# Positions of routed pairs found one sequence at a time, and a refinement whose bias and scaling move to other engines

**Profile.** The page is one execution under the profiler, slowest core; times in us unless marked ns, Lnnn a source line. Parts: engine busy times, 40 slices in busy tenths (PEclk is TensorE's granted clock), DMA queues, the critical chain, the costliest instruction groups (busy, mean ns, idle before and its releaser), DMA issues.

```text
span 1473.3 us, 21572 instructions
## 1 busy us (share of the span) xinstructions
PE 1054.7 (72%) x6882; PEld 632.6 (43%) x6882; DVE 1025.2 (70%) x1947; ACT 846.3 (57%) x1308; POOL 509.4 (35%) x604
## 2 busy tenths in 40 slices
PE   4788879698989887754314677448787888853887
PEld 2334445354545443432103455224444666632554
DVE  0676466566576753567664999847988889983897
ACT  1115444444445464453663888717787999981575
POOL 7103132222233232730771000076533544106870
PEclk9759898888999999777566978769897999985999
DMA  4973554727281610990222555477632544315442
GB/s 64 172 101 74 72 105 77 106 55 110 50 137 55 91 42 15 235 300 37 98 101 98 159 187 173 163 237 230 209 118 72 173 144 147 84 58 154 143 140 72
DMA packets 151755, 178.83 MB, mean 121 GB/s; under 512 B 33207, under 2 KB 127826, under 8 KB 151517
## 3 DMA queue, kind: packets, MB, share of 16 engines
q1 hardware_dynamic: 134624, 124.85, 36.4%
q0 software_dynamic: 17024, 52.58, 11.8%
HBM read 100.25 MB, written 76.87 MB: 120 GB/s over the span
## 4 chain that ended last, share of the span: by engine, by line
DVE 17%; ACT 12%; PE 10%; issue 9%; POOL 6%; DMA 4%; SPq 1%; DVEq 0%; POOLq 0%; ACTq 0%
PE exp_ps L2068 4%; ACT ct L1507 3%; POOL xs_dram L1344 3%; ACT ct L1518 2%; DVE state L1905 2%; PE exp_ps L2046 2%; POOL xg L1351 2%; ACT L1519 1%; DMA rb<-L_ffn_integration_weight 1%; DMA rs_dram<-rb 1%; ACT e_xT L1431 1%; SPq L1183 1%; DVE rb L1822 1%; DVE rb L1820 1%; DVE e_xT L1629 1%
## 5 line engine op out<-in xcount | busy, mean ns | idle before, releaser
L543 ACT ACTIVATE probs<-att_ps 128x512 f32<-128x512 f32 x320 | 175.9, 610 | 165.1 <-PE att_ps L783 164.2
L605 DVE TENSOR_REDUCE neg_max<-att_ps 128x1 f32<-128x512 f32 (+3 forms) x448 | 217.1, 533 | 68.2 <-PE att_ps L774 66.5
L773 PE MATMUL att_ps<-k_stack,q_stack 96*128 96x512 bf16 (+3 forms) x512 | 161.6, 357 | 66.8 <-DVE neg_max L605 32.6
L1351 POOL DMA_INDIRECT xg<-rs_dram,pos x64 | 72.5, 1133 | 212.9 <-DMA rs_dram<-rb 180.4
L2068 PE MATMUL exp_ps<-w_top,h_hl 128*128 (+2 forms) x280 | 88.3, 379 | 62.1 <-issue 31.9
L783 PE MATMUL att_ps<-q_stack,k_stack 98*128 98x512 bf16 (+3 forms) x512 | 126.2, 321 | 6.9 <-DMA q_stack<-max_parts 4.7
L2046 PE MATMUL exp_ps<-e_ident,state 128*128 128x128 f32 x400 | 60.7, 305 | 94.4 <-DVE state L1905 34.3
L774 PE MATMUL att_ps<-mask_q,identb 128*128 128x128 bf16 x512 | 125.5, 251 | 0.0
L773 PEld LDWEIGHTS att_ps<-k_stack,q_stack 96*128 96x128 bf16 x512 | 54.2, 108 | 139.4 <-DVE neg_max L605 92.7
L2171 PE MATMUL exp_ps<-e_xT,w 128*128 128x128 f16 x432 | 103.4, 241 | 13.9 <-DVE e_xT L1629 13.7
L450 POOL TENSOR_TENSOR wait_carrier<-wait_carrier 128x1 f32<-128x1 f32 x64 | 12.3, 193 | 291.0 <-ACT probs L543 291.0
(11 more groups left out here) (269 smaller groups left out, 2735.4 us busy)
## 6 DMA issues: line engine op xcount, KB each, us to landing
rs_dram<-rb SPq DMA_DIRECT2D x18, 1024.0 KB, 4.9
parts_dram<-parts SPq DMA_DIRECT2D x48, 256.0 KB, 2.7
q_stack<-parts_dram SPq DMA_DIRECT2D x96, 128.0 KB, 5.7
k_stack<-parts_dram SPq DMA_DIRECT2D x96, 128.0 KB, 8.5
xs_dram<-zeros SPq DMA_DIRECT2D x18, 520.0 KB, 9.1
xg<-xs_dram SPq DMA_DIRECT2D x18, 520.0 KB, 6.1
rs_dram<-rb SPq DMA_DIRECT2D x18, 512.0 KB, 2.9
xv_dram<-state SPq DMA_DIRECT2D x16, 512.0 KB, 4.7
```

The lines of the kernel that those rows point to most:

```text
L543: nc.scalar.activation(probs[:, pair % 4, u, :], src, ACT.Exp).then_inc(free, 1)
L605: return v.tensor_reduce(out, scores, AX.X, ALU.max, negate=True)
L773: t_.matmul(out, stationary, moving, start=True, stop=False)
L1351: g_.indirect_dma_start(cb1(t)[:, k, :], None, rs1_dram, IndirectOffsetOnAxis(pos[:, 2 * t + k:2 * t + k + 1], 0)).then_inc(cb_full[t % CB ...
```

**Old kernel.**

| | us |
|---|---|
| median of 3 runs (lowest, highest) | 1471.01 (1469.12, 1474.87) |
| the profiled execution: its time | 1475.0 |
| its span, first to last instruction | 1473.3 |
| busy: PE / DVE / ACT / POOL | 1054.7 / 1025.2 / 846.3 / 509.4 |
| mean granted TensorE clock | 0.851 |

**Computes.**

```python
logits = gelu(xf @ router_w1 + router_b1) @ router_w2 + router_b2
topk_p, topk_i = top_k(softmax(logits), 2)          # two experts per token
integrated, v = xf, 0
for _ in range(2):
    ctx = concat(integrated, v)
    x_sh, v_sh = inl(gelu(ctx @ shared_w1 + b) @ shared_w2 + b, integrated, v)
    x_r, v_r = sum over the two experts of weight * inl(gelu(ctx @ w1[e]) @ w2[e], ...)
    halt = sigmoid(gelu(integrated @ halt_w1) @ halt_w2 + b)
    integrated, v = mix of shared, routed and old, by halt
refined = gelu(integrated @ refine_w1 + refine_b1) @ refine_w2 + refine_b2
out = layernorm(xf + integration_weight * refined)
# inl: v' = sigmoid(a) v - softplus(b)(x - mu);  x' = x + 0.1 sigmoid(g) v'
```

**Change tried.**

- **Regions.** `xs_dram` gives each expert a region of its own (REGION = 4224 rows), with 8 x 128 spare rows behind. So a pair's row is known without the other experts' totals: region start, plus the pairs of that expert in earlier groups, plus its rank in its own group.
- **Routing** now also writes the group's one-hot rows (`route`), and finds the positions of the group before (`ranks` on PE: nine small products, which replace the two large ones; `places` on DVE: six small operations). The ring has one more fill for each group. The constants for it are written earlier on POOL, ahead of `center(2)` and of the scaling of the late halves of the weights.
- **Scatter** of group g waits for the positions of group g alone. `center(7)` comes behind `scatter(0)`. Behind the last scatter POOL writes 128 rows of zeros behind each expert's last pair (eight indirect transfers); the 18 transfers of zeros go, one for the spare rows comes.
- **Sort**: the scan over 64 columns goes. DVE still gets the tiles of each expert from the counts, then the row of `xs_dram` for each of the 72 tiles (`rows`), and the packed position of each pair for the gathers (written to `pos` at the end of the shared stage).
- **Loads of quads**: four transfers for each quad, each at a row that SP reads from `rows` (`value_load`), instead of one at a fixed row.
- **Refinement**: `residual` goes from POOL. The bias is split on DVE into three fp16 rows and added by PE with one more product for each tile. Normalising goes from DVE to ACT (`Identity` with a scale and a bias for each row, behind the table load of `rstd`); DVE computes `shift` for it.

```diff
-        FILLS += ["rank", "tot"]
+        FILLS += [f"rk{GROUPS - 1}", "tot"]
...
-            for q in range(QUADS):
-                sync.dma_start(quad_rows(xs_dram, q), zeros[:].unsqueeze(1).to_broadcast([P, NT, XW])).then_inc(pads_zero, 16)
+            sync.dma_start(xs_dram[E * REGION:].rearrange("(t p) d -> p t d", p=P),
+                           zeros[:].unsqueeze(1).to_broadcast([P, E, XW])).then_inc(spare_zero, 16)
...
-                load(xg_it1(q), quad_rows(xs_dram, q), xg_full[q % B_RING])
+                for t in range(NT):
+                    row = sync.value_load(rows[0:1, q * NT + t:q * NT + t + 1], min_val=0, max_val=E * (REGION + P) - P)
+                    sync.dma_start(xg_it1(q)[:, t, :], xs_dram[ds(row, P), :]).then_inc(xg_full[q % B_RING], 16)
...
+            pool.wait_ge(sort_consts, 1)
+            center(2)
...
-            pool.wait_ge(pos_ready, 1)
-            pool.wait_ge(pads_zero, 16 * QUADS)
-            for t in range(TILES):
-                for k in range(2):
-                    g_.indirect_dma_start(xs_dram, IndirectOffsetOnAxis(pos[:, 2 * t + k:2 * t + k + 1], 0),
-                                          xs[:, t, :], None).then_inc(pairs_moved[t // NT], 16)
+            def scatter(g):
+                pool.wait_ge(pos_ready, g + 1)
+                for t in range(g * NT, (g + 1) * NT):
+                    for k in range(2):
+                        g_.indirect_dma_start(xs_dram, IndirectOffsetOnAxis(pos[:, 2 * t + k:2 * t + k + 1], 0),
+                                              xs[:, t, :], None).then_inc(pairs_moved[t // NT], 16)
+
+            scatter(0)
+            center(7)
+            for g in range(1, GROUPS):
+                scatter(g)
+            pool.wait_ge(counts_ready, 1)
+            for e in range(E):
+                g_.indirect_dma_start(xs_dram, IndirectOffsetOnAxis(tail[:, e:e + 1], 0), zeros[:],
+                                      None).then_inc(pads_zero, 16)
...
-            def residual(g):
-                pool.wait_ge(x1_full[g % 2], 16 * (g // 2 + 1))
-                g_.tensor_tensor(x1b[g % 2], x1b[g % 2], rf_b2.unsqueeze(1).to_broadcast([P, NT, D]),
-                                 ALU.add).then_inc(x1b_ready, 1)
...
+            def normalise(g):
+                act.wait_ge(shift_ready, g + 1)
+                if g:
+                    act.wait_ge(final_stored, 16 * g)
+                for i in range(NT):
+                    last = s.activation(final[:, i, :], res[:, i, :], ACT.Identity, scale=norm["rstd"][:, i:i + 1],
+                                        bias=shift[:, i:i + 1])
+                last.then_inc(final_ready, 1)
...
+                v.tensor_copy(top_f[:], top_at[:, :, 0:2]).then_inc(dve_step, 1)
+                then()
+                if g == 0:
+                    dve.wait_ge(sort_consts, 1)
+                own = slice(g * J, (g + 1) * J)
+                v.tensor_tensor(onehot[:, own, :].rearrange("p (t k) e -> p t k e", k=2),
+                                top_f[:].unsqueeze(3).to_broadcast([P, NT, 2, E]),
+                                numbers[:].unsqueeze(1).unsqueeze(1).to_broadcast([P, NT, 2, E]),
+                                ALU.is_equal).then_inc(onehot_ready, 1)
+
+            def places(g):
+                own = slice(g * J, (g + 1) * J)
+                src, free = filled(f"rk{g}")
+                dve.wait_ge(onehot_ready, g + 1)
+                v.tensor_reduce(in_tile[:], onehot[:, own, :].rearrange("p j e -> p e j"), AX.X, ALU.add)
+                v.tensor_tensor(rank_at[:, 0], src[:, 0:J * E].rearrange("p (j e) -> p j e", e=E),
+                                region[:, 0, :].unsqueeze(1).to_broadcast([P, J, E]), ALU.add).then_inc(free, 1)
+                freed(f"rk{g}")
+                v.tensor_tensor(earlier[:, (g + 1) % 2], earlier[:, g % 2],
+                                in_tile[:].unsqueeze(1).to_broadcast([P, J, E]), ALU.add)
+                v.tensor_tensor(rank_at[:, 1], rank_at[:, 0], onehot[:, own, :], ALU.mult).then_inc(dve_step, 1)
+                then()
+                v.tensor_reduce(pos_f[:, own], rank_at[:, 1], AX.X, ALU.add).then_inc(dve_step, 1)
+                then()
+                v.tensor_copy(pos[:, own], pos_f[:, own]).then_inc(pos_ready, 1)
...
-            total, run = sort_view(0), [sort_view(1), sort_view(2)]
-            v.tensor_copy(total, src.rearrange("p (j e) -> p e j", e=E)).then_inc(free, 1)
+            count = small[:, 7, :]
+            v.tensor_copy(count, src[:, 0:E]).then_inc(free, 1)
             freed("tot")
-            prev, d = total, 1
-            J = 2 * TILES
-            while d < J:
-                nxt = run[0] if prev is not run[0] else run[1]
-                v.tensor_copy(nxt[:, :, 0:d], prev[:, :, 0:d])
-                v.tensor_tensor(nxt[:, :, d:], prev[:, :, d:], prev[:, :, 0:J - d], ALU.add).then_inc(dve_step, 1)
-                then()
-                prev, d = nxt, 2 * d
-            count = prev[:, :, J - 1]
...
+            v.scalar_tensor_tensor(small[:, 5, :], small[:, 5, :], float(P), region[:, 0, :], ALU.mult,
+                                   ALU.subtract).then_inc(dve_step, 1)
+            then()
+            v.tensor_tensor(rows[:], skipped, tile_rows[:], ALU.add).then_inc(tiles_ready, 1)
+            moved = vs_flat[:, 512 * 3:512 * 4].rearrange("p (j e) -> p j e", e=E)
+            moved_by = vs_flat[:, 512 * 7:512 * 7 + 2 * TILES]
+            v.tensor_tensor(moved, onehot[:], small[:, 5, :].unsqueeze(1).to_broadcast([P, 2 * TILES, E]),
+                            ALU.mult).then_inc(dve_step, 1)
+            then()
+            v.tensor_reduce(moved_by, moved, AX.X, ALU.add).then_inc(dve_step, 1)
+            then()
+            v.tensor_tensor(pos_f[:], pos_f[:], moved_by, ALU.add).then_inc(dve_step, 1)
...
-                normalised(nc, final, res, norm).then_inc(final_ready, 1)
+                v.scalar_tensor_tensor(shift[:], norm["mv"][:, :, 0], -1.0, norm["rstd"][:], ALU.mult,
+                                       ALU.mult).then_inc(shift_ready, 1)
...
+            for part in range(3):
+                v.tensor_copy(bias_part, rf_b2).then_inc(dve_step, 1)
+                then()
+                v.tensor_tensor(rf_b2, rf_b2, bias_part, ALU.subtract)
+                row = ident[:, part:part + 1]
+                if part == 0:
+                    last = v.tensor_scalar(bias_acc, bias_part, row, None, ALU.mult)
+                else:
+                    last = v.scalar_tensor_tensor(bias_acc, bias_part, row, bias_acc, ALU.mult, ALU.add)
+                last.then_inc(dve_step, 1)
+                then()
+            v.tensor_copy(bias_rows, bias_acc).then_inc(bias2_scaled, 1)
...
+            def ranks(g):
+                pe.wait_ge(onehot_ready, g + 1)
+                if g:
+                    pe.wait_ge(pos_ready, g)
+                else:
+                    pe.wait_ge(sort_consts, 1)
+                oh = onehot[:, g * J:(g + 1) * J, :].rearrange("p j e -> p (j e)")
+                dst, done = ring(f"rk{g}")
+                t_.matmul(dst[:, 0:J * E], before[:], oh, start=True, stop=False)
+                for s in range(1, J):
+                    t_.matmul(dst[:, s * E:J * E], ones[:], oh[:, 0:(J - s) * E], start=False, stop=False)
+                t_.matmul(dst[:, 0:J * E], ones[:], earlier[:, g % 2].rearrange("p j e -> p (j e)"), start=False,
+                          stop=True).then_inc(done, 1)
...
+            ranks(GROUPS - 1)
+            pe.wait_ge(pos_ready, GROUPS)
+            dst, done = ring("tot")
+            t_.matmul(dst[:, 0:E], ones[:], earlier[:, GROUPS % 2, 0, :], start=True, stop=True).then_inc(done, 1)
...
+                    t_.matmul(o, ones[:], bias_rows, start=True, stop=False)
                     for c in range(RC):
                         if t == 0:
                             pe.wait_ge(h_ready, EWS + RC * g + c + 1)
-                        t_.matmul(o, gp[:, 0, c, tok], rf2[:, 0, c, :], start=(c == 0), stop=False)
+                        t_.matmul(o, gp[:, 0, c, tok], rf2[:, 0, c, :], start=False, stop=False)
```

More of the change, by code:

```diff
@@ L1297, in _ @@
             center(1)
+            g_.memset(ones[:], 1.0).then_inc(const_step, 1)
+            then()
+            g_.memset(before[:], 1.0).then_inc(const_step, 1)
+            then()
+            g_.affine_select(out=before[:], in_=before[:], compare_op=ALU.is_ge, fill=0.0,
+                             base=-1, pattern=[[1, P]], channel_multiplier=-1).then_inc(const_step, 1)
+            then()
+            g_.memset(earlier[:, 0], 0.0).then_inc(const_step, 1)
+            then()
+            g_.iota(numbers[:], [[1, E]], base=0, channel_multiplier=0,
+                    allow_small_or_imprecise_dtypes=True).then_inc(const_step, 1)
+            then()
+            g_.iota(region[:, 0, :], [[REGION, E]], base=0, channel_multiplier=0,
```

(25 more changed lines are left out.)

109 lines of the change are left out of this document (57 added, 52 removed).

**Forecast.** No engine was busy for three quarters of the span; waits from sort to first sorted quad and in the refinement mattered. 1475.0 - 16.0 - 12.6 = 1446.4, less 4.0 for the median 1442.4, said as 1443; range 1434 to 1458.

**After the run.** Run time went down by 1.4%.

The changed kernel took 1452.62 us (median of four runs, 1448.48 to 1454.5), the kernel before 1470.71 (four runs, 1469.12 to 1474.87): a ratio of 0.9861 with a 95% interval of 0.983 to 0.9892. It is faster by 18 us, where 28 were forecast. The two intervals overlap, and together they put the gain between 16 and 33 us. The profiled execution took 1454.13 us (span 1452.4, granted clock 0.859), 20.9 less than that of before.

What follows compares the result with a forecast made beforehand.

Steps and rivals of the forecast that it cites:

- the two places: Where time was lost: from the sort to the first sorted quad, and the refinement; gains of 16.0 and 12.6 us.
- front part: From routing and sort to the first sorted quad: DVE's first quad at 771.8 instead of 787.85, gain 16.0 us.
- Early constants: POOL's constants and center(2) ahead of the scaling: its end moves 4 us, covered by ACT's 5.98 us idle, cost 0.
- `center(7)` behind the first scatters: POOL's addition among the scatters: 2.4 us in their sum, which ends at 727, zeros at 738.
- Position steps: One-hot and places in the routing: logits of group 7 come 6.9 us later; groups 0 to 1 cost nothing.
- Logits to the shared rounds: 6.2 us from group 7's logits to the sort, then 8.1 of sort; DVE enters at 700.0, 4.6 us late.
- Shared rounds without waits: DVE's shared rounds lose 18.1 us of waits for scatters: 71.6 us instead of 89.7, ending at 771.6.
- The rival in which scatters slow each other and the routing: POOL needs 1.85 us a scatter, first quad at 784, gain 4 instead of 16, 1455 us; chance 0.04.
- Loads: SP's 72 quad loads with register reads: 1.1 us each, 4.4 for a quad, nothing on the path.
- The bound of the rival: SP bounds the sorted quads: the loop grows once a load costs over 2.3 us, up to 1504 us; chance 0.04.
- Refinement, 12.6: Bias off POOL, scaling on ACT: PE bounds rounds at 12.0 us; gain 2.7 + 11.0 - 1.1 = 12.6 us.
- The first term: In the refinement, the third group's gather ends 2.4 us earlier without POOL's bias, so combine2 starts 2.7 us earlier.

Runs made afterwards that it cites:

- repeated kernel: The changed kernel, unaltered, run again on another chip: 1447.92 us, ratio 0.9818 to the kernel before there.
- center2_late: Changed kernel with GpSimd's center(2) moved back behind the scaling of the expert weights: ratio 0.9801 to the kernel before.
- center7_early: Changed kernel with GpSimd's center(7) moved to behind center(6), ahead of the scatters of group 0: 1447 to 1448 us, given for the three kernels with a moved center.
- both_centers: Changed kernel with center(2) behind the weight scaling and center(7) behind center(6), ahead of the first scatters: 1447.72 us.
- quad_early: both_centers with ranks and places(g-1) ahead of group g's logits, and DVE's first operations on sorted rows ahead of the last shared update: 1436.89 us, ratio 0.9753.
- reads_four: Changed kernel with SP reading each row number four times instead of once ahead of each quad load: it cost 58.7 us.

**Why the prediction was right, and where its sum was off.**

The sign, the two places and the order of the size were right, and 1452.6 is inside the range. Of the gain of 28.6 against the profiled execution 20.9 came. The sum is off in one term, the front part: 9.65 instead of 16.0. The other 1.35 us of the miss are the 2.2 lost ahead of T0, which are not the change's, less 0.9 that the rest gave beyond the forecast. In the repeated kernel's execution the front part is 11.8, and its median, 27.3 under that of before, lies close to the forecast; how near the time came to the forecast is in part a matter of the chip and the execution, while the two errors named first stand in both traces.

*Early constants, cost nothing (between 0 and +6, 0 taken).* This step failed. The trace of before had its bound: I moved the scaling's end by 4 us and set 5.98 us of idle time against it. By center2_late the wait costs 3.8 us at `w_top` in the mean, and 4.2 at the first quad in one pair of executions (2.0 in the other). The cover was the idle time of one engine ahead of one load, while the delay arrives there together with that of the early position steps, and the loop behind has no slack.

*`center(7)` behind the first scatters, 2.4 us in the scatters' sum alone.* Mis-sized: I had seen splits stretched beside GpSimd's additions in the refinement and did not ask beside what the moved addition would stand. It costs 2.2 to 2.7 us up to the logits of group 3, of which 1.5 are left at the first abs in center7_early and 2.0 when the other is gone (both_centers against center2_late). Together the two are 6.15 us at the first quad, where the miss is 6.35; against the repeated kernel 4.0 of 4.2.

*Position steps, 6.9 us from group 3 to 7.* Measured 7.3, and 6.9 without the two delays. Step by step it is 1.6, 1.5, 1.9 and 2.35 where I had 1.6, 1.6, 1.9 and 1.8. The first three are firm for the changed order (10.35, 9.89 and 7.25 us in the executions compared); the last is not, since that step took between 4.4 and 7.1 us in executions of the same code, so the sum's agreement is in part luck. Those up to group 3 cost 1.4 (both_centers against before), where I had 0.

*Logits to the shared rounds.* 14.3 forecast (6.2 and 8.1), 13.2 measured; the sort itself took 7.8. So DVE entered the shared rounds 11.3 us late, not 4.6, and 5.0 without the two delays.

*Shared rounds without waits, 71.6 us.* Measured 71.5. Scatters began at 640.4. They were slower than taken, 1120 ns in the mean instead of 1027, since one was held 7 us by DVE's split; nobody waited for that. The rival in which scatters slow each other and the routing did not come as a price: the zeros ended at 744.8, 7 us later than forecast, and DVE took up the first quad only at 780.4. The Trainium skill, SBUF — State Buffer (Who interferes with whom), says that whoever issues first gets the shared ports for the whole instruction and the other fully blocks. The trace agrees for a scatter issued behind DVE's split, which was held until the split was over, here by a `tensor_tensor` with two inputs in SBUF. It does not agree for the addition: that began 0.41 us behind the split, kept its own 2.36 us, and the split got 2.66 longer. This side, DVE held by GpSimd, I had not worked out.

*Loads, 1.1 us each, nothing on the path.* Measured 1.34 with its read, 1.42 from one load's start to the next in a quad ((4.59 - 0.34) / 3). The bound of the rival was set at 2.3 and lies near 2.1, since the store belongs to the queue's round and a quad takes 8.83 us, not 9.3.

*Refinement, 12.6.* Measured 13.5 (3.3 + 11.4 - 1.2), of which 0.7 came from the quads ahead of it. The first term, 2.7 for the earlier gather, came as 2.6 in the changed kernel (20.9 us from `combine2(0)` to `combine2(2)` for 23.5); but the same code took 23.0 to 23.4 in center2_late, center7_early, both_centers, quad_early and reads_four, so this term is not firm. Rounds of 12.02 us with PE as the bound, ACT's scaling 0.52 each (2.07 / 4), the end 1.2 later: each as forecast. By the Trainium skill, ScalarE: Activation LUTs (What ACT_TABLE_LOAD costs), I had estimated 0.49 for such a scaling; the trace agrees nearly, with 0.52.

**What to carry to other kernels.**

Before moving an operation of an in-order engine, write down what it waits for: here one line, moved ahead of a scaling, carried a wait for a transfer into another engine's chain, and idle time further on is cover only once for all delays that arrive there. An addition on GpSimd is not free beside DVE: it adds about its own length (2.0 to 2.7 us for 2.36) to the split, copy or small operation of DVE that it meets, and where that stands between two engines that wait for each other the whole gain can hang on it. Take such additions away, or place them where DVE waits.

**What the runs showed of the hardware.**

- GpSimd and DVE hold each other in both directions. A 64x6144 `tensor_tensor` of DVE held an indirect DMA of GpSimd for 6.18 to 7.04 us (0.96 alone) until it was over. A GpSimd addition of 2.36 us put 2.66 us on the same DVE operation (9.20 for 6.54) when it began 0.41 us behind it, 2.0 (8.55) when it began 0.23 us ahead, and 2.18 on a copy (2.46 for 0.28).
- A value read into a register on SyncE costs 0.48 us between two loads and 0.98 behind a store.
- One kernel had two timelines, split by which of two GpSimd operations met the same DVE split.
- One step of the routing, with the same code, took 4.4 us at a granted TensorE clock of 1.00 and 6.1 to 7.1 us at 0.73 to 0.85. What made the clock differ between executions is not shown.
